# Summing the constant rows of two cross-attention layers on VectorE instead of GpSimd

### What is the reference?

```python
def _layer_norm(x, scale, offset):
    mu = jnp.mean(x, axis=-1, keepdims=True)
    var = jnp.var(x, axis=-1, keepdims=True)
    return (x - mu) * jax.lax.rsqrt(var + LN_EPS) * scale + offset

def _cross_attention(q_in, kv_in, wq, bq, wk, bk, wv, bv, wo, bo, bias_k, bias_v):
    b, q_len, _ = q_in.shape
    t = kv_in.shape[1]
    qh = (q_in @ wq + bq).reshape(b, q_len, H, K)
    kh = (kv_in @ wk + bk).reshape(b, t, H, K)
    vh = (kv_in @ wv + bv).reshape(b, t, H, K)
    kh = jnp.concatenate([kh, jnp.broadcast_to(bias_k, (b, 1, H, K))], axis=1)
    vh = jnp.concatenate([vh, jnp.broadcast_to(bias_v, (b, 1, H, K))], axis=1)
    scale = jnp.sqrt(jnp.asarray(K, q_in.dtype))
    logits = jnp.einsum('bqhk,bthk->bhqt', qh, kh) / scale
    weights = jax.nn.softmax(logits, axis=-1)
    ctx = jnp.einsum('bhqt,bthk->bqhk', weights, vh).reshape(b, q_len, H * K)
    return ctx @ wo + bo

def _forward(x, xf_1, xf_2, ...):
    h = _layer_norm(x, ln1_scale, ln1_offset)
    x = x + _cross_attention(h, xf_1, wq1, ..., bias_k1, bias_v1)
    h = _layer_norm(x, ln2_scale, ln2_offset)
    x = x + _cross_attention(h, xf_2, wq2, ..., bias_k2, bias_v2)
    h = _layer_norm(x, ln_mlp_scale, ln_mlp_offset)
    return x + jax.nn.gelu(h @ w_fc1 + b_fc1, approximate=False) @ w_fc2 + b_fc2
```

### What does the change do?

The product and the additions become one fused multiply-add a head (`scalar_tensor_tensor`, 32 in all) on VectorE, which reads the ring slot directly; the intermediate `bvw` goes. They are placed in VectorE's program order in pairs or fours between the softmax steps. The waits for `bvw_done` (reload of the ring's output-weight part, the MLP weights' loads, the high parts of the second MLP's weights) become waits for `rowc_done`. GpSimd keeps the query bias columns.

```diff
--- before.py
+++ after.py
@@ -191,7 +191,6 @@
         WK_lo = sb("WK_lo", [P, NG, DC, GC], F32R, c=part1)
         VW_hi = sb("VW_hi", [P, NG, PAIRS, D], F32R, c=part1)
         VW_lo = sb("VW_lo", [P, NG, PAIRS, D], F32R, c=part1)
-        bvw = sb("bvw", [P, GH, D], c=part1)
         rowc = sb("rowc", [P, LAYERS, D], c=part1)
         mx = sb("mx", [P, 2, QT, GH], c=part1)
         sm = sb("sm", [P, 2, QT, GH], c=part1)
@@ -289,7 +288,7 @@
 
                     wait(sp, used[kind], g - SLOTS + 1)
                     if kind == "o":
-                        wait(sp, "bvw_done", g - SLOTS + 1)
+                        wait(sp, "rowc_done", GH * (g - SLOTS + 1))
                     sp.dma_start(wring(g, kind), a["wgroups"][g, KINDS.index(kind)]
                                  ).then_inc(sem(f"w{kind}_in{g % SLOTS}"), 16)
 
@@ -311,7 +310,7 @@
             def mlp_loads(n):
 
                 sp.wait_ge(sem("kfold_mm"), SLOTS + n + 1)
-                sp.wait_ge(sem("bvw_done"), SLOTS + n + 1)
+                sp.wait_ge(sem("rowc_done"), GH * (SLOTS + n + 1))
                 sp.wait_ge(sem("vfold_mm"), SLOTS + n + 1)
                 for half in range(2):
                     sp.dma_start(w_full[n][:, W_HALF[half]], a["wmlp"][n][:, W_HALF[half]]
@@ -371,29 +370,13 @@
                 nc.gpsimd.tensor_tensor(bqk_lo[:, g % NG], bqk[:, g % 2], bqk_hi[:, g % NG].bitcast(F32), ALU.subtract
                                         ).then_inc(sem("bqkl_done"), 1)
 
-            def row_constant(g):
-
-                w_in(pool, g, "o")
-                wait(pool, "rowc_done", GH * g)
-                nc.gpsimd.tensor_tensor(bvw[:], wring(g, "o").rearrange("p (h d) -> p h d", d=D),
-                                        const("biasv", g * GH, (g + 1) * GH).unsqueeze(2).broadcast_to([P, GH, D]), ALU.mult
-                                        ).then_inc(sem("bvw_done"), 1)
-                pool.wait_ge(sem("bvw_done"), g + 1)
-                for h in range(GH):
-                    wait(pool, "rowc_done", GH * g + h)
-                    nc.gpsimd.tensor_tensor(rowc[:, g // NG], rowc[:, g // NG], bvw[:, h], ALU.add
-                                            ).then_inc(sem("rowc_done"), 1)
-
             pool.wait_ge(sem("pool_const"), 1)
             root(0)
-            query_bias(0); query_bias(1)
-            pool.wait_ge(sem("bo_in"), 16)
-            row_constant(0)
-            for g in range(2, NG):
-                query_bias(g); row_constant(g - 1)
-            row_constant(NG - 1); query_bias(NG)
+            for g in range(NG + 1):
+                query_bias(g)
             root(1)
-            query_bias(5); row_constant(4); row_constant(5); query_bias(6); query_bias(7); row_constant(6); row_constant(7)
+            for g in range(NG + 1, G):
+                query_bias(g)
             low_weights(0, (0,))
             root(2)
 
@@ -918,7 +901,7 @@
 
             act.wait_ge(sem("vfold_mm"), G)
             act.wait_ge(sem("kfold_mm"), G)
-            act.wait_ge(sem("bvw_done"), G)
+            act.wait_ge(sem("rowc_done"), GH * G)
             for part in range(len(W_PART)):
                 w_high(1, part)
 
@@ -1057,6 +1040,18 @@
                 wait(dve, "p_mm", g - 1)
                 V.tensor_tensor(pn[:, g % 2].rearrange("p t (h k) -> p t h k", k=T), by_head(p_sb[:, g % 2])[:, :, :, 0:T],
                                 rs[:, g % 2].unsqueeze(3).broadcast_to([P, QT, GH, T]), ALU.mult).then_inc(sem("pn_done"), 1)
+
+            def row_constant(g, heads=range(GH)):
+
+                if heads[0] == 0:
+                    w_in(dve, g, "o")
+                    if g == 0:
+                        dve.wait_ge(sem("bo_in"), 16)
+                for h in heads:
+                    head = g * GH + h
+                    wait(dve, "rowc_done", head)
+                    V.scalar_tensor_tensor(rowc[:, g // NG], wring(g, "o")[:, h * D:(h + 1) * D], const("biasv", head, head + 1),
+                                           rowc[:, g // NG], ALU.mult, ALU.add).then_inc(sem("rowc_done"), 1)
 
             x_sum = ps[:, AV, :].rearrange("p (t d) -> p t d", t=QT)
             norm_source = (x_sb[:], x_sum, x_sum)
@@ -1099,8 +1094,10 @@
             dve.wait_ge(sem("bvd_done"), 1)
             kv_turned(0); norm_halves(0); kv_turned(1); wk_lo(0); vw_lo(0); wk_lo(1); maxima(0); less_max(0); sums(0); weights(0)
             for g in range(2, NG):
-                kv_turned(g); vw_lo(g - 1); maxima(g - 1); pt_lo(g - 2); less_max(g - 1); sums(g - 1); weights(g - 1); wk_lo(g)
-            kv_turned(4); vw_lo(3); maxima(3); less_max(3); pt_lo(2); sums(3); weights(3); wk_lo(4)
+                kv_turned(g); vw_lo(g - 1); maxima(g - 1); pt_lo(g - 2); less_max(g - 1); row_constant(g - 2, (0, 1))
+                sums(g - 1); weights(g - 1); row_constant(g - 2, (2, 3)); wk_lo(g)
+            row_constant(2, (0, 1)); kv_turned(4); row_constant(2, (2, 3)); vw_lo(3); maxima(3); less_max(3); pt_lo(2)
+            row_constant(3, (0, 1)); sums(3); weights(3); row_constant(3, (2, 3)); wk_lo(4)
             pt_lo(3)
             norm_stats(1)
             kv_turned(5)
@@ -1111,8 +1108,10 @@
             V.tensor_copy(mask_f[row], mask_i[row]).then_inc(sem("mask_step"), 1)
             dve.wait_ge(sem("mask_step"), 1)
             V.tensor_scalar(mask_g[row], mask_f[row], 0.0, MASKED, ALU.is_equal, ALU.mult).then_inc(sem("mask_done"), 1)
-            maxima(4); less_max(4); sums(4); weights(4); maxima(5); kv_turned(6); less_max(5); kv_turned(7); vw_lo(5); sums(5)
-            wk_lo(6); weights(5); pt_lo(4); vw_lo(6); maxima(6); less_max(6); wk_lo(7); sums(6); weights(6)
+            maxima(4); less_max(4); row_constant(4, (0, 1)); sums(4); weights(4); row_constant(4, (2, 3)); maxima(5); kv_turned(6)
+            less_max(5); row_constant(5, (0, 1)); kv_turned(7); vw_lo(5); sums(5); row_constant(5, (2, 3))
+            wk_lo(6); weights(5); pt_lo(4); row_constant(6); vw_lo(6); maxima(6); less_max(6); row_constant(7, (0, 1))
+            wk_lo(7); sums(6); weights(6); row_constant(7, (2, 3))
             pt_lo(5); maxima(7); less_max(7); pt_lo(6); sums(7); weights(7); vw_lo(7); pt_lo(7)
 
             vb_row, ob_row = rows_bc[:, 2, :], rows_bc[:, 3, :]
```

### Where does the old version spend its time?

How to read it: one execution, slowest core, us unless ns; L and a number is a source line. 1 busy time by engine, 2 the same in 40 slices (tenths; PEclk the granted TensorE clock), 3 DMA queues, 4 the chain that set the end, 5 groups by cost and what they waited for, 6 DMA issues and landing times. The chain is left out here.

```text
span 174.2 us, 3062 instructions; the slowest of 8 cores (170.9 to 174.2 us)
## 1 busy us (share of the span) xinstructions
PE 158.4 (91%) x1159; PEld 124.0 (71%) x1161; DVE 106.4 (61%) x209; ACT 80.0 (46%) x146; POOL 82.6 (47%) x97
## 2 busy tenths in 40 slices
PE   6779899999999969999898789889979999988993
PEld 2237688889897747789696289769857566565993
DVE  0032847757691894897988785587786774015741
ACT  3012514333252331272459589736766548344620
POOL 4011493959980599469987691057991000001000
PEclk9999999999999996999999999999999999999999
DMA  6899999999999149999100000000000000000001
GB/s 96 250 319 338 318 347 319 329 317 355 322 314 292 54 120 384 249 231 292 58 0 0 0 0 4 0 0 0 0 4 0 2 4 0 0 0 0 4 0 60
DMA packets 6897, 23.42 MB, mean 134 GB/s; under 512 B 995, under 2 KB 2147, under 8 KB 6244
## 3 DMA queue, kind: packets, MB, share of 16 engines
q1 hardware_dynamic: 6884, 23.24, 43.3%
HBM read 22.98 MB, written 0.26 MB: 133 GB/s over the span
## 5 line engine op out<-in xcount | busy, mean ns | idle before, releaser
L384 POOL TENSOR_TENSOR rowc<-rowc,bvw 128x256 f32<-128x256 f32 x32 | 24.5, 765 | 2.5
L458 PE MATMUL ps<-ring,ctxT 128*64 128x256 f32 x128 | 18.2, 430 | 2.3 <-DMA ring<-in_wgroups 2.3
L350 POOL TENSOR_TENSOR rstd<-vareps,mhalf 128x2 f32<-128x2 f32 x4 | 2.8, 702 | 36.9 <-DVE vareps L1226 25.2
L458 PEld LDWEIGHTS ps<-kT,ring 128*128 128x128 f32 x128 | 14.9, 192 | 1.7 <-issue 1.7
L458 PE MATMUL ps<-kT,ring 128*128 128x65 f32 x128 | 15.3, 273 | 0.9 <-DVE WK_lo L1024 0.7
L458 PEld LDWEIGHTS ps<-ring,ctxT 128*64 128x64 f32 x128 | 9.3, 152 | 9.2 <-issue 3.9
L378 POOL TENSOR_TENSOR bvw<-ring,consts 128x1024 f32<-128x1024 f32 x8 | 15.6, 1949 | 0.4
L358 POOL TENSOR_TENSOR w_lo<-ring,w_hi 128x2048 fp32r<-128x2048 f32 x3 | 14.2, 4740 | 0.8 <-ACT w_hi L905 0.6
L874 ACT ACTIVATE kv_raw<-ps 128x512 f32<-128x512 f32 x8 | 4.8, 595 | 20.1 <-PE ps L458 20.1
L1198 DVE TENSOR_REDUCE mx<-ps 128x2 f32<-128x640 f32 x16 | 12.7, 820 | 0.9 <-PE ps L458 0.6
L980 ACT ACTIVATE plat<-ps 128x512 f32<-128x512 f32 x16 | 8.7, 595 | 7.8 <-PE ps L458 7.7
(11 more groups left out here) (166 smaller groups left out, 433.0 us busy)
## 6 DMA issues: line engine op xcount, KB each, us to landing
ring<-in_wgroups SPq DMA_DIRECT2D x32, 512.0 KB, 14.7
ring<-in_wmlp SPq DMA_DIRECT2D x4, 1024.0 KB, 7.7
l1w<-in_l1w SPq DMA_DIRECT2D x1, 1024.0 KB, 11.0
rows_bc<-in_rows SPq DMA_DIRECT2D x4, 128.0 KB, 10.7
x_sb<-in_x SPq DMA_DIRECT2D x1, 256.0 KB, 8.0
out<-out_sb SPq DMA_DIRECT2D x2, 128.0 KB, 1.8
consts<-in_consts SPq DMA_DIRECT2D x1, 99.0 KB, 6.1
ctxT<-in_ctxT SPq DMA_DIRECT2D x1, 64.0 KB, 2.0
```

Source lines behind the costliest of these rows:

```text
L350: nc.gpsimd.tensor_tensor(rstd[:], vareps[:], mhalf[:].unsqueeze(1).broadcast_to([P, QT, 1]), ALU.pow).then_inc(sem("rstd_done"), 1)
L384: nc.gpsimd.tensor_tensor(rowc[:, g // NG], rowc[:, g // NG], bvw[:, h], ALU.add).then_inc(sem("rowc_done"), 1)
L458: return pe.matmul(o, w, r, start=start, stop=stop, **k)
```

### How long did it take before?

| | before |
|---|---|
| measured time, median of 3 runs | 176.39 us |
| span of the profiled execution, slowest core | 174.2 us (cores 170.9 to 174.2) |
| TensorE matmul busy | 158.4 us (91%), 1159 instructions |
| VectorE busy | 106.4 us (61%), 209 instructions |
| ScalarE busy | 80.0 us (46%) |
| GpSimd busy | 82.6 us (47%), 97 instructions |
| TensorE busy, 30 to 50 us | 20.0 of 20 us, VectorE 13.8, GpSimd 16.9 |
| TensorE busy, 60 to 80 us | 18.4 of 20 us, VectorE 15.8, GpSimd 15.0, granted clock 0.91 |
| TensorE busy, 80 to 98 us | 15.7 of 18 us, VectorE 14.7, GpSimd 14.2 |

### Faster or slower?

Change in run time: +1.6%.

The changed kernel takes 179.47 us (median of five runs) against 176.40 us (also five); the ratio is 1.0157, 95% interval [1.0122, 1.0192], so it is slower by about 2.8 us, at 179.2 us. One of the five, 185.36 us, had two cores at a lower clock and is left out of the ratio.

The account below looks back on a forecast made before the run. TensorE was taken to bound both cross-attention layers. The terms 1.8 + 1.5 - 1.64 gave about +1.7 us; as some loss may hide, the forecast was 177.6 us, range 175.3 to 179.4.

Parts of the forecast that it names:

- An add at 0.43 us: Each of VectorE's 32 fused multiply-adds, estimated from the SBUF subtraction of the same shape; 14 us in all.
- Stall at the end of layer 0: VectorE reaches the last row constant only behind the softmax weights, delayed by adds: TensorE stalls about 1.8 us.
- Layer 1, net +1.5 us: Four adds (1.7 us) ahead of WK's low half, later ones keeping the queue behind: 1.5 us more at layer's end.
- an old 0.85 us stall: Layer 1, behind the weights' multiply: it goes, already counted inside the 1.5 us.
- The 1.64 us stall ahead of layer 1's first logits: TensorE's stall there goes, a gain of 1.64 us, as VectorE's SBUF-only instructions shrink without GpSimd's tensor work.
- one cast of 0.95 us: VectorE's cast ahead of layer 1's first logits should take about 0.3 us, so the 1.64 us stall goes.
- the weights' multiply: VectorE's 2.40 us multiply in layer 1 should take 0.7 us without GpSimd's tensor work beside it.
- The ring's loads: Slots of the weight ring come free later, but the loads keep several us of lead.
- The half-clock stretch as the way to a faster kernel: Lower-clock matmuls after the 1.64 us stall: without that dip, and none triggered by layer 0's stall, 1.9 us return.
- The 175.9 us: Time forecast if the clock dip goes too and 1.9 us come back; faster overall was given 0.27.
- shaded it to 1.2: The terms summed to about +1.7 us; some loss may hide, so the forecast was put at 177.6 us.

### Why the change made the kernel slower, and what the prediction missed

**The cause.** The kernel lost 2.8 us (ratio 1.0157) because the fused adds stand in VectorE's program order ahead of low halves and sums for which TensorE waits next (the operands are split in a high and a low part, and VectorE makes the low ones). This is shown: with the same adds, at the same number and size, and only layer 1's 16 moved to earlier places, eight of them into VectorE's idle stretches between the layers, the kernel took 175.55 us, ratio 0.9966 to the kernel before; with the adds in place but cut to 8 of 256 columns it took 173.93 us; with layer 0's returned to GpSimd 176.68 us. By this last run 2.3 of the 2.8 us come from layer 0, where the adds cost two stalls of TensorE (0.67 and 1.71 us) and there was no stall to win back (TensorE busy 20.0 of 20 us from 30 to 50 us before); the other 0.5 us is what layer 1 costs after its gains. Whether layer 0's adds, too, could be moved to where they cost nothing stays open. Removing only the ring slots' dependence on the adds, with the first MLP's weights loaded 10 us earlier, left it at 179.35 us.

**The account**, in stretches of TensorE on cores at full clock. Each layer ends with the product of its row constant with ones; layer 1 is taken from one such product to the next. In the changed kernel 0.67 + 1.71 us of stall end layer 0. From there to the end of layer 1 it takes 38.90 us, where the kernel before takes 37.77 and the kernel before with GpSimd's row constants cut to 8 columns takes 34.89. So handing over the work had a gain of 2.9 us in layer 1, and 4.0 us were paid back in the same stretch. With 2.4 us in layer 0 and 0.4 us at the third norm the cost is 6.8 us; the measured ratios give 0.0381 of 176 us, 6.7 us. The gain measured by itself is 3.9 us (0.0224 of 176 us). 6.7 less 3.9 is the 2.8 us of the result. Of the gain the stretches show 3.1 us (2.9 in layer 1, 0.2 at the third norm); the other 0.8 us are put down to the stretch at half clock, below.

**Point by point.**

- Forecast: slower, 177.6 us, 175.3 to 179.4. Slower was right, and so was the mechanism in the main; the size was not, 2.8 us in place of 1.2. The 179.2 us of the ratio lie just inside the range, the median of all five runs, 179.47 us, just above it. Of the 1.6 us between 177.6 and 179.2, some 0.5 are missing in layer 0 and some 0.6 in layer 1 (by the run with layer 0 returned to GpSimd, +0.5 against a forecast of 1.5 - 1.64 = -0.1), and 0.5 were taken off the sum.
- An add at 0.43 us, taken from a subtraction of the same shape: too low. The fused add took 505 ns on average. The shape was the same, but not the operation, and a pair took 1.00 us where two at 0.43 make 0.86, so in a chain of stalls each pair came 0.14 us late.
- Stall at the end of layer 0, put at 1.8 us: it was 2.38 us. The wait for the last add was well sized (1.71); the 0.67 us ahead of the value matmuls, caused by the adds in front of `pT_lo` (the low half of the turned softmax weights), was left out.
- Layer 1, net +1.5 us after the loss of an old 0.85 us stall: this is the term that was furthest off. New stalls of 0.74, 1.75 and 0.81 us stand against the 0.85, net 2.45. The count had no stall before the value folding (0.74), and it missed that the adds are themselves slowed by the query-bias work that stays on GpSimd: one pair took 1.51 us in place of 1.00, right in front of the low half of WK.
- The 1.64 us stall ahead of layer 1's first logits goes: right, and by the forecast cause, since with GpSimd's row constants cut to 8 columns and VectorE's program untouched it went too. But the reason given, one cast of 0.95 us that shrinks to 0.3, is worth 0.67 us only. Two casts and a subtraction stood in the wait; together they took 1.68 us less. And the weights' multiply that had taken 2.40 us took 0.69.
- The ring's loads come free later but keep their lead: right. They do come later (the first MLP weights were issued at 71.69 us where a kernel without the wait for the adds issued them at 61.70), and it cost nothing: ratio 1.0166 without that wait against 1.0157 with it.
- The half-clock stretch as the way to a faster kernel: it did not disappear. It moved behind the new 1.74 us stall. (The 175.9 us given for this way doesn't come out of its parts either: 177.6 less 1.9 is 175.7.)
- With the terms as measured the sum is 2.4 in layer 0, 1.1 net in layer 1 and 0.2 at the third norm, 3.7 us on cores at full clock. On the slowest cores the kernel before had paid for its half-clock stretch as well, so there layer 1 takes 39.34 us before and 39.19 after, no loss at all, and the sum is some 2.4 us. The measured 2.8 lies between. I had 1.7 and shaded it to 1.2, which had no row behind it.

**Reading the contention.** Before, in layer 1:

```profile
83.44 1.89 POOL L378 TENSOR_TENSOR bvw<-ring,consts 128x1024 f32<-128x1024 f32 x1
83.48 2.40 DVE L1058 TENSOR_TENSOR pn<-p_sb,rs 128x512 f32<-128x512 f32 x1
```

GpSimd's multiplication began 0.04 us earlier and ended at 85.33 us; VectorE's ended 0.55 us after it, and by itself it takes 0.69 us. So VectorE did next to nothing while GpSimd ran, as far as GpSimd's spans, which are rough, tell. The Trainium skill, "SBUF — State Buffer", section "Who interferes with whom", has the rule: a VectorE instruction with two SBUF inputs contends with a GpSimd instruction that reads SBUF. By that rule the trace agrees: 2.40 us in place of 0.69, while subtractions with one input in PSUM kept their length beside GpSimd (0.67 us at 78.82 us, within a GpSimd multiplication from 77.71 to 80.06). For two engines that block each other, the section "Summary: rules for kernel authors" of that page of the Trainium skill says "Schedule whichever is off the critical path". No run here left the row constants on GpSimd and moved them to other times, so what that would bring is not shown. A cast with a single SBUF input was stretched too, 0.95 us beside GpSimd in place of 0.28.

**The clock.** After the same stall of 1.64 us, cores 0 and 2 of the kernel before ran at a lower granted clock for some 3.5 us and the others did not. Core 2, then core 1 (us, then busy time and count of TensorE's matmuls, its weight loads, VectorE, ScalarE and GpSimd, then granted clock, DMA share, GB/s):

```profile
64.00:67.00 3.00, 2.84 (x15) 2.70 (x16) 1.80 (x4) 0.00 (x0) 2.75 (x3) 0.72 0.95 371
67.00:70.00 3.00, 3.00 (x19) 1.59 (x18) 1.79 (x3) 0.64 (x1) 2.77 (x4) 0.71 0.99 339
```

```profile
62.40:65.40 3.00, 3.00 (x22) 2.49 (x24) 2.25 (x4) 0.00 (x0) 2.78 (x3) 1.00 0.92 380
```

A mean of 0.72 is a mixture of the two levels, 2.4 and 1.2 GHz; from 66 to 68 us alone core 2 was granted 0.50. It cost 1.5 us: 39.3 us from product to product on those two cores, 37.77 on the other six. In the changed kernel four of eight cores have such a stretch, between 77 and 83 us, behind the 1.74 us stall; there it costs only 0.1 to 0.3 us, because at half clock TensorE arrives too late to meet the next stall of 0.81 us. In the kernels without a stall over 1.2 us between the products no core had one. But the length of the stall alone doesn't decide: the 1.71 us stall at the end of layer 0, longer than the 1.64, was followed by such a stretch on none of the 24 cores of the three kernels that have it (the changed one, the one without the slots' wait, the one with layer 1's adds moved). What else it takes stays open.

### What carries over to other kernels?

When work moves to an engine that is busy but not the bottleneck, write down its program order and count, for each result that the bottleneck waits for next, what now stands ahead of it; the same 32 adds cost 2.8 us or gave 0.6 us depending on where layer 1's stood. Price the new instruction by its own operation, not by a neighbour's shape, and count the work that stays on the other engine as contention for it. Measure gain and cost apart: cutting the moved work to a few columns in its old place (here -3.9 us) says what the move can bring at most.

### What was not expected of the hardware?

- A `scalar_tensor_tensor` of 128x256 fp32 in SBUF takes 484 ns (median, smallest 474), and a `tensor_tensor` subtraction of that shape 427 ns. Cut to 8 columns it still takes 227 ns, so nearly half of the 484 ns doesn't shrink with the width.
- One that began 0.03 us after a GpSimd subtraction of 0.74 us took 989 ns, the longest of the 32.
- The same stall is followed by a half-clock stretch on some cores of a run and not on others: on two of eight behind 1.64 us before, on four of eight behind 1.74 us after, and on none behind the 1.71 us stall that ends layer 0 after.
